# A graph network's self loops: from a VectorE sum to a diagonal product on TensorE, and the next block's cell one-hots ahead of the values

**Trace summary.** One profiled execution on the slowest core, in us unless ns is written; L12 is line 12 of the kernel. 1 busy time (PEld: TensorE's weight loads), 2 busy tenths in 40 slices (PEclk: granted clock), 3 DMA queues, 4 the chain that ended last, 5 costly groups with the idle time before them and its releaser, 6 DMA issues.

```text
span 2708.7 us, 65114 instructions
## 1 busy us (share of the span) xinstructions
PE 2459.9 (91%) x20499; PEld 2058.8 (76%) x20500; DVE 1644.1 (61%) x3440; ACT 875.3 (32%) x1921; POOL 263.7 (10%) x210
## 2 busy tenths in 40 slices
PE   2883999999999999999999999949999999999998
PEld 2883878787787878778898898837777777777776
DVE  8999899999999999972333333443333333333333
ACT  1555555555555555451111111112222222222221
POOL 0000000000000000000022102221112112112112
PEclk9996999999999999999999999969999999999999
DMA  4000222222222222226677777751221212222211
GB/s 129 0 0 8 86 92 87 92 87 91 85 92 87 90 86 92 87 93 185 201 231 231 218 213 231 232 177 28 31 31 32 33 31 33 32 31 33 32 31 24
DMA packets 188127, 251.15 MB, mean 93 GB/s; under 512 B 25236, under 2 KB 184195, under 8 KB 187575
## 3 DMA queue, kind: packets, MB, share of 16 engines
q1 hardware_dynamic: 160096, 216.84, 25.5%
q0 software_dynamic: 20352, 26.26, 5.7%
q10 hardware_dynamic: 7596, 6.94, 0.7%
HBM read 131.14 MB, written 119.46 MB: 93 GB/s over the span
## 4 chain that ended last, share of the span: by engine, by line
PE 66%; DVE 17%; issue 12%; DVEq 2%; DMA 1%; ACT 1%; SPq 0%; ACTq 0%; POOLq 0%
PE ps L1180 25%; PE ps L1360 18%; PE ps L1377 11%; PE ps L1150 3%; DVE hid L1607 3%; PE ps L1369 3%; DVE late L1651 2%; DVE late L1613 2%; DVE late L1638 2%; PE ps L1162 2%; PE ps L1197 2%; DVE w L1520 1%; DVE late L1619 1%; DVE w L1521 1%; PE ps L1350 1%
## 5 line engine op out<-in xcount | busy, mean ns | idle before, releaser
L1180 PE MATMUL ps<-w 128*128 128x256 f16 x4802 | 592.0, 276 | 13.6 <-issue 13.6
L1180 PE MATMUL ps<-acc,w 128*128 128x256 f16 x4802 | 541.9, 273 | 6.0 <-DMA w<-cells 6.0
L1180 PEld LDWEIGHTS ps<-acc,w 128*128 128x128 f16 x4802 | 470.4, 99 | 60.1 <-issue 6.7
L1180 PEld LDWEIGHTS ps<-w 128*128 128x128 f16 x4802 | 457.9, 99 | 72.5 <-issue 13.9
L1360 PE MATMUL ps<-w,tiles 128*128 x1696 | 507.9, 452 | 2.9 <-DVE hid L2047 2.2
L1360 PEld LDWEIGHTS ps<-w,tiles 128*128 128x128 f32 x1696 | 322.1, 190 | 156.3 <-issue 5.6
L912 ACT CAST w<-ps 128x896 f16<-128x896 f32 x343 | 310.0, 904 | 308.9 <-PE ps L1162 291.6
L1651 DVE TENSOR_TENSOR late<-late,w 128x1792 bf16<-128x1792 bf16 (+1 forms) x392 | 377.5, 984 | 6.8 <-PE ps L1162 3.7
L2047 DVE TENSOR_TENSOR hid<-hid,ps 128x684 f32<-128x684 f32 x106 | 91.9, 867 | 320.8 <-PE ps L1369 294.4
L754 POOL DMA_INDIRECT expert_lists<-late,pos_i x98 | 98.0, 1000 | 1708.0 <-DVE pos_i L1989 1680.2
L1162 PE MATMUL ps<-late 128*128 128x128 bf16 x2401 | 198.0, 221 | 54.6 <-DVE late L1651 47.9
(11 more groups left out here) (251 smaller groups left out, 2711.3 us busy)
## 6 DMA issues: line engine op xcount, KB each, us to landing
cells<-w SPq DMA_DIRECT2D x343, 224.0 KB, 1.9
w<-cells SPq DMA_DIRECT2D x343, 224.0 KB, 3.2
tiles<-expert_lists SPq DMA_DIRECT2D x106, 130.0 KB, 2.1
w<-rest_rows SPq DMA_DIRECT2D x49, 128.0 KB, 3.1
acc<-in_x SPq DMA_DIRECT2D x1, 6144.0 KB
late<-in_x SPq DMA_DIRECT2D x48, 128.0 KB, 2.4
out_rows<-late ACTq DMA_DIRECT2D x48, 128.0 KB, 3.3
w<-in_w SPq DMA_DIRECT2D x23, 237.0 KB, 2.9
```

Of the source, the lines that this page charges most:

```text
L1180: mm = nc.tensor.matmul(psSum[dr], cells[q][:, c], of[:, part, q * CELLS + c], start=q == 0 and c == 0 and part == 0, stop=q == BATCHES - ...
```

**Timings so far.**

- time, median of 3 runs: 2706.68 us (2706.05 to 2706.98)
- the profiled execution: 2710.48 us, span 2708.7 us
- TensorE matmul, VectorE, ScalarE busy: 2459.9 us (91%), 1644.1 us (61%), 875.3 us (32%)
- one block, 599.36 to 618.62 us: span: 19.26 us, granted clock 1.00
- in that block: TensorE, VectorE, ScalarE busy: 17.58, 18.02, 10.03 us
- ScalarE's waits for VectorE's sum, 250 to 1100 us: 76.0 us in 41 waits

**Task.**

```python
x = x + gnn(layernorm(x))        # 6250 nodes, 256 features, 200000 directed edges and 6250 self loops
x = x + ffn(layernorm(x))        # 8 experts, the best 2 for each token

def gnn(x):
    deg  = segment_sum(ones, dst);  dis = rsqrt(deg);  norm = dis[src] * dis[dst]
    def conv(z, W, b):
        return segment_sum((z @ W)[src] * norm[:, None], dst) + b
    z = conv(relu(conv(x, W1, b1)), W2, b2)
    return z / max(norm_of_rows(z), 1e-12)
```

**Patch.** Three edits. The first unit of the next block's cell one-hots goes ahead of the two value operations in VectorE's queue. VectorE's `take_sums` goes: ScalarE makes a diagonal matrix of the block's loop factors, and TensorE multiplies it with the block's rows into psSum ahead of the last batch. ScalarE's `scale_agg` reads psSum directly.

```diff
--- before.py
+++ after.py
@@ -288,7 +288,8 @@
 
         near_cols = CLASSES * SC // 2
         near = tiles2[:, 0:near_cols].bitcast(BF16).rearrange("p (c s t) -> p c s t", c=CG, t=2)
-        assert near_cols <= 1200
+        loop_diag = tiles2[:, near_cols:near_cols + 2 * P].rearrange("p (r n) -> p r n", r=2)
+        assert near_cols + 2 * P <= 1200
         z_now = tiles2[:, 1200:1200 + D]
         zT_now = tiles2[:, 1200 + D:1200 + 2 * D].rearrange("p (k n) -> p k n", k=KC)
         dis = sb("dis", [P, NBLK])
@@ -877,6 +878,11 @@
                 nc.scalar.copy(loops[:, one], psSlot[:, 0, NB:SC]).then_inc(slots_kept, 1)
                 gate(act, slots_kept, b + 1)
                 nc.scalar.activation(scaled_loops[:, one], loops[:, one], ACT.Identity, bias=row_scale[:, one], scale=row_scale[:, one]).then_inc(loops_scaled, 1)
+                gate(act, loops_scaled, 2 * b + 1)
+
+                if not first:
+                    gate(act, cells_used, BATCHES * b)
+                nc.scalar.activation(loop_diag[:, par], ident[:], ACT.Copy, scale=scaled_loops[:, one]).then_inc(loops_scaled, 1)
 
             def highs(first, count):
 
@@ -911,11 +917,11 @@
                     gate(act, cells_used, n + 1)
                 nc.scalar.copy(cells[q].rearrange("p t n -> p (t n)"), ps[:, 2 * r:2 * r + 2, :].rearrange("p a n -> p (a n)")[:, 0:CELLS * P]).then_inc(cells_ready, 1)
 
-            def scale_agg(b):
-
-                gate(act, sums_taken, b + 3)
+            def scale_agg(b, r):
+
+                gate(act, cells_used, BATCHES * b + 2 * BATCHES)
                 gate(act, agg_turned, b + 1)
-                nc.scalar.activation(z_now, acc_block(b), ACT.Copy, scale=dis_unscaled[:, bass.ds(b, 1)]).then_inc(agg_scaled, 1)
+                nc.scalar.activation(z_now, psSum[r], ACT.Copy, scale=dis_unscaled[:, bass.ds(b, 1)]).then_inc(agg_scaled, 1)
 
             def cut_agg(b, r):
 
@@ -946,7 +952,7 @@
                     elif not last:
                         take_cells(d + 1, 0, 1 - dr, False)
                     if q == 0 and not first:
-                        scale_agg(d - 1)
+                        scale_agg(d - 1, 1 - dr)
                     if q == 1 and slots_of_next:
                         keep_ranks(d + 1, last=not bucket)
                     if q == 2 and not first:
@@ -966,7 +972,7 @@
                 block_cells(2 * i + 2, 0, i)
             block_cells(NB - 2, 1, (NB - 3) // 2, bucket=False)
             block_cells(NB - 1, 0, (NB - 3) // 2, bucket=False, slots_of_next=False, last=True)
-            scale_agg(NB - 1)
+            scale_agg(NB - 1, 0)
             cut_agg(NB - 1, 0)
             keep_product(NB - 1, 0, (NB - 1) // 2)
             with if_left(act, left_regs):
@@ -1171,10 +1177,15 @@
                     pe.wait_ge(cells_back[q], 16 * d + 16)
                 if q == 0:
 
-                    pe.wait_ge(sums_taken, d + (NB * layer + 1))
                     if layer == 0:
                         pe.wait_ge(parts2_made, d + 1)
+                    else:
+                        pe.wait_ge(sums_taken, d + (NB + 1))
                 of = (parts, parts2)[layer]
+                if layer == 0 and q == BATCHES - 1:
+
+                    pe.wait_ge(loops_scaled, 2 * d + 2)
+                    nc.tensor.matmul(psSum[dr], loop_diag[:, dr], acc_block(d), start=False, stop=False, skip_group_check=True)
                 for c in range(CELLS):
                     for part in range(PARTS):
                         mm = nc.tensor.matmul(psSum[dr], cells[q][:, c], of[:, part, q * CELLS + c],
@@ -1427,7 +1438,7 @@
             v = nc.vector
 
             dve.sem_inc(first_added, 2)
-            dve.sem_inc(sums_taken, 2)
+            dve.sem_inc(sums_taken, 2 + NB)
             dve.sem_inc(parts2_made, 2)
             dve.sem_inc(more_added, 1)
             dve.sem_inc(product_out, 2)
@@ -1654,12 +1665,6 @@
                 if a == 1:
                     ins.then_inc(cell_hots_made, 1)
 
-            def take_sums(d, dr):
-
-                gate(dve, cells_used, BATCHES * d + 2 * BATCHES)
-                gate(dve, loops_scaled, d + 1)
-                v.scalar_tensor_tensor(acc_block(d), acc_block(d), scaled_loops[:, bass.ds(d, 1)], psSum[dr], ALU.mult, ALU.add).then_inc(sums_taken, 1)
-
             def low2(b, r):
 
                 gate(dve, high2_made, b + 1)
@@ -1682,8 +1687,6 @@
 
 
                 cell_hots(d, dr, 1, 1)
-                if not first:
-                    take_sums(d - 1, 1 - dr)
                 if slots_of_next:
                     slot_hots(d + 1, 0)
                     slot_hots(d + 1, 1)
@@ -1699,12 +1702,12 @@
                     slot_hots(d + 1, 2)
                 cell_hots(d, dr, 3, 0)
                 cell_hots(d, dr, 3, 1)
+                if not last:
+                    cell_hots(d + 1, 1 - dr, 0, 0)
+                    cell_hots(d + 1, 1 - dr, 0, 1)
                 if bucket:
                     values(d + 2, 0)
                     values(d + 2, 1)
-                if not last:
-                    cell_hots(d + 1, 1 - dr, 0, 0)
-                    cell_hots(d + 1, 1 - dr, 0, 1)
                 if not first:
                     low2(d - 1, 1 - dr)
                 if bucket:
@@ -1777,7 +1780,6 @@
             block_hots(NB - 1, 0, bucket=False, slots_of_next=False, last=True)
             dve.wait_ge(left_summed, 1)
             v.tensor_copy(left_i[:], psLeft).then_inc(left_known, 1)
-            take_sums(NB - 1, 0)
             low2(NB - 1, 0)
 
             def hots(to, k, r, b):
```

**Effect.** Slower: a run takes 0.84% more time than it did.

The changed kernel takes 2729.43 us (median; 2729.13 to 2733.86) against 2706.83 us before: a ratio of 1.0084, interval 1.0067 to 1.0102. It is slower, by 22.6 us.

What follows compares the result with a forecast made beforehand. VectorE and TensorE were taken to bound layer 1's 19.26 us blocks in turn; +0.8 - 0.39 = +0.4 us a block over 46 blocks made +19 us, so 2725 us, range 2713 to 2735.

Steps and rivals of the forecast that it cites:

- The main cause: VectorE, layer 1 of the graph stage: cell one-hots need ScalarE's slot copies, starting near 626.6 instead of 625.81, +0.8 us a block.
- a ring: Layer 1 of the graph stage: VectorE and TensorE bound the blocks in turn, one block every 19.26 us.
- The case for the other side: VectorE's wait: copies come as early as the product's signal, only 0.39 us remain, 18 us less, 2689 us; faster 0.16.
- In-order queue: VectorE runs its queue in order, so values that could have started wait too; the exchange gives nothing back.
- The sum on VectorE: Ahead of the slot one-hots on VectorE: its removal takes 0.39 us a block out of the ring.
- The diagonal product: TensorE, end of the block: two fp32 passes, some 0.4 us, but in its idle time.
- The longer wait: VectorE, before the cell one-hots: waiting for ScalarE's slot copies adds 0.8 us a block to the ring.
- the signal: From the end of ScalarE's second slot copy at 626.47 to VectorE's start near 626.6: about 0.1 us.
- the clock: Layer 1 of the graph stage: blocks taken to repeat every 19.26 us at full clock; no drop counted.
- The cast in front of the copies: ScalarE makes the slot copies behind its cast of a cell batch, so the second ends only at 626.47.

**Why the prediction was right, and where its sum was off.**

The forecast was 2725 us, slower by some 19 us; 2729.43 us was measured, 22.6 us slower.

- **The main cause** of the slowdown was named: the next block's cell one-hots, moved ahead of the values in VectorE's queue, put at its head an operation that waits for ScalarE's slot copies, where the values had waited only for TensorE's slot product. VectorE and TensorE form a ring with one turn a block (TensorE's slot products need VectorE's slot one-hots, and VectorE's next operations need those products), and VectorE's wait in it grew from 0.93 to 1.93 us. With this exchange alone the kernel took 2751.35 us (before: 2705.69 us); with the rest of the change alone 2681.72 us. So the exchange gives +45.7 us and the rest -24.0 us, together 21.7 us of the 22.6 us. The case for the other side, that the copies come as early as the product's signal, did not hold: VectorE started 1.0 us later.
- **In-order queue.** The prediction said that the values, though ready, wait behind the blocked one-hots. With one of the two values moved ahead again the wait was back at 0.90 us and the kernel took 2681.58 us, so the wait was the whole loss; the exchange itself gave nothing back, as forecast. The Trainium skill, "PSUM — Partial Sum Buffer", section "Engine vs sequencer instructions", calls the queues of ScalarE and VectorE strict FIFO. The trace agrees: two values of 2.09 us together started at 713.21, behind one-hots that were released at 711.20, although the product they needed was what had set ScalarE's copies going before 710.55.
- **The sum on VectorE** was to free 0.39 us a block: from the wait to the slot one-hots VectorE needed 11.21 us before and 10.82 us after. Right.
- **The diagonal product** was to cost some 0.4 us of TensorE's idle time and nothing of the ring. It took 0.65 us of busy time a block and added 0.35 to 0.48 us to TensorE's stream. With the diagonal and without the exchange the block was 18.88 us, less than the 19.26 us before by just what the sum had taken, so it cost the ring nothing. The path was right; of the price, the 0.4 us is about the mean of one pass (380 ns) in the group it was read from, and two were needed.
- **Mis-sized: the wait.** The longer wait was to add 0.8 us a block to the ring; it added 0.99 us. The copies ended where the forecast had them, 0.80 us behind the end of the slot product (710.06 to 710.86; before 0.81 us), but VectorE started 711.20 - 710.86 = 0.34 us behind the second one, where 0.1 us had been allowed for the signal, a term for which no row was given. So the block grew by 0.60 us and not by 0.41 us: 47 of the 49 intervals between blocks grew by about that (45 by 0.60 us, two at the start by 0.99 and 0.62 us), which makes 28.6 us where 46 x 0.41 = 19 us were forecast.
- **Missed: the clock.** The prediction took every block at full clock. Before, seven of 49 blocks had a batch at 1.2 GHz, 1.66 us each, 11.6 us in all; in the changed kernel no steady block had one. 28.6 - 11.6 = 17.0 us, and between the first and last marks the two traces differ by 978.95 - 961.82 = 17.1 us. The profiled executions differ by 2727.4 - 2708.7 = 18.7 us. The profiled one of before (2710.48 us) lay 3.65 us above the median of before, hence the 22.6 us between the medians. What that difference is made of was not traced; the mean granted clock points at the number of blocks at 1.2 GHz, as of eight executions beside the experiments the longest three (2707.2 to 2710.64 us) had 0.974 and the other five 0.975 or 0.976. The two errors, a wait taken too short and a clock not thought of, had opposite signs, so the total came nearer than its terms; that part of the agreement is luck.
- **The cast in front of the copies** was read as part of the delay. With the copies put ahead of this cast of a cell batch the changed kernel took 2716.8 us and VectorE still waited 1.69 us: the cast is 0.24 us of the added 1.0 us, and the way over a third engine, 0.76 us, is the larger part.

**What to carry to other kernels.**

Before two operations of one in-order queue are exchanged, compare what each waits for: not which is wanted sooner, but whose last input arrives first. An operation whose input goes over one more engine arrives later by that engine's start, its work and its signal, here 0.76 us for two copies that take 0.31 us, and 1.0 us with a cast in front of them. A ready operation of that length put in front hid it here: with one value ahead the loss was gone. Where a change has two parts, time each alone: here a gain of 24.0 us was hidden in a loss of 22.6 us.

**What the runs showed of the hardware.**

- From the end of ScalarE's short copy to VectorE's start 0.33 to 0.34 us passed (710.86 to 711.20; 705.47 to 705.80), from the end of TensorE's slot product to VectorE's start 0.14 us by the chain of waits before (625.67 to 625.81). The ends of products are modelled in this profile, so how far the two signals themselves differ is not shown; the way over ScalarE, 0.76 us more than the direct one, is measured at VectorE's wait (1.69 against 0.93 us).
- All six kernels are at a lower clock in part from 220 to 270 us. In the steady blocks behind that, TensorE's clock fell only in the two kernels that keep the sum on VectorE (seven blocks before, six with the exchange alone), each time for about one batch; in the block of before that was looked at it was 0.50. There it fell behind waits of TensorE of 1.00 and 0.68 us, and in a block with the exchange alone (0.53) behind 1.16 and 0.68 us. In the four kernels with the diagonal the second wait is 0.28 us, and no steady block is prolonged, even where the first wait is 1.27 us. Whether the shorter second wait or the added matmuls keep the clock up was not tried. The Trainium skill, "TensorE: Matmul & The Clock Gate", section "What's actually happening", has two levels, 1.2 and 2.4 GHz; the trace agrees, with 0.50 and 1.00 granted in neighbouring stretches.
